# Batch output of a feed-forward stage: scaling on ScalarE, residual sums on GpSimd, and another order of the last tile

**Profiler page.** The page is one execution under the profiler, slowest core; times in us unless marked ns, Lnnn a source line. Parts: engine busy times, 40 slices in busy tenths (PEclk is TensorE's granted clock), DMA queues, the critical chain, the costliest instruction groups (busy, mean ns, idle before and its releaser), DMA issues. The chain is left out here.

```text
span 1812.0 us, 19907 instructions
## 1 busy us (share of the span) xinstructions
PE 1631.3 (90%) x6342; PEld 865.7 (48%) x6342; DVE 1265.4 (70%) x1309; ACT 971.1 (54%) x1099; POOL 1076.4 (59%) x558
## 2 busy tenths in 40 slices
PE   2999989998989998999999998865999899899895
PEld 2433333443333343333343333323788678678674
DVE  5268685666875566676556767632888998998996
ACT  2247674445765345566444767323556556556553
POOL 0036665454655455565455657722887788788784
PEclk8999999999999999999999999877999999999998
DMA  8201020023210013211002201129001111111111
GB/s 290 88 18 30 18 68 21 18 65 99 59 65 7 26 57 95 77 30 47 7 18 88 82 7 36 53 72 348 27 1 70 53 64 71 53 64 71 52 42 70
DMA packets 85060, 114.39 MB, mean 63 GB/s; under 512 B 12242, under 2 KB 45530, under 8 KB 84954
## 3 DMA queue, kind: packets, MB, share of 16 engines
q1 hardware_dynamic: 84954, 113.07, 18.7%
HBM read 70.59 MB, written 42.33 MB: 62 GB/s over the span
## 5 line engine op out<-in xcount | busy, mean ns | idle before, releaser
L593 POOL TENSOR_TENSOR part_sum<-part_sum,probs 128x1024 f32<-128x1024 f32 x192 | 454.0, 2364 | 241.9 <-ACT probs L702 229.3
L1402 PE MATMUL ffn_psum<-x_parts,w 128*128 128x512 f32 x1408 | 363.9, 401 | 40.2 <-DVE yT L1379 20.0
L698 ACT ACTIVATE probs<-score_psum 128x1024 f32<-128x1024 f32 x256 | 249.4, 1023 | 275.9 <-PE score_psum L1048 273.9
L827 DVE TENSOR_TENSOR probs<-probs,max_psum 128x1024 f32<-128x1024 f32 x256 | 299.1, 1209 | 61.9 <-PE max_psum L1066 49.0
L1402 PEld LDWEIGHTS ffn_psum<-x_parts,w 128*128 128x128 f32 x1408 | 263.7, 191 | 116.7 <-DVE yT L1379 37.2
L816 DVE TENSOR_TENSOR run_max<-score_psum,run_max 128x1024 f32<-128x1024 f32 x192 | 234.6, 1222 | 97.6 <-ACT probs L698 90.2
L1048 PE MATMUL score_psum<-qT,kT 64*128 64x512 f32 x1024 | 268.9, 641 | 31.9 <-DVE run_max L816 27.8
L702 ACT ACTIVATE probs<-probs 128x1024 f32<-128x1024 f32 x256 | 262.1, 1060 | 57.5 <-DVE probs L827 54.2
L1004 PE MATMUL general_psum<-probs,v 128*64 128x512 f32 x1024 | 239.9, 611 | 14.1 <-DVE x_out L860 8.1
L589 POOL TENSOR_TENSOR part_sum<-probs 128x1024 f32<-128x1024 f32 x32 | 75.5, 2358 | 265.9 <-PE general_psum L1013 191.1
L1379 DVE SCALAR_TENSOR_TENSOR yT<-ffn_psum,consts,yT 128x1024 f32<-128x1024 f32 x160 | 203.5, 1274 | 5.9 <-PE ffn_psum L1412 5.9
(11 more groups left out here) (102 smaller groups left out, 1914.0 us busy)
## 6 DMA issues: line engine op xcount, KB each, us to landing
x_parts_scratch<-x_parts SPq DMA_DIRECT2D x64, 256.0 KB, 2.8
x_parts<-x_parts_scratch SPq DMA_DIRECT2D x16, 1024.0 KB, 7.0
x_in<-in_L_attn_x_dram SPq DMA_DIRECT2D x48, 256.0 KB, 2.7
ffn_values<-stage SPq DMA_DIRECT2D x33, 256.0 KB, 3.5
w<-ffn_values SPq DMA_DIRECT2D x11, 768.0 KB, 18.9
residual<-in_L_attn_x_dram SPq DMA_DIRECT2D x32, 256.0 KB, 3.5
x_scratch<-x_out SPq DMA_DIRECT2D x32, 256.0 KB, 2.6
residual<-x_scratch SPq DMA_DIRECT2D x32, 256.0 KB, 4.0
```

What stands on the lines that cost most here:

```text
L593: nc.gpsimd.tensor_tensor(part_sum[:], part_sum[:], probs[:, c % 2, t], ALU.add).then_inc(part_sum_step, 1)
L698: nc.scalar.activation(probs[:, c % 2, t], score_psum[:, g % 2], ACT.Copy).then_inc(raw_done, 1)
L827: nc.vector.tensor_tensor(probs[:, c % 2, t], probs[:, c % 2, t], max_psum[:], ALU.add).then_inc(add_done, 1)
L1402: last = nc.tensor.matmul(psum[:, bank, half, :], w[:, i, WHICH[m] * KT + k, :], x_parts[:, x_slot(n, k), part, half * NC:(half + 1) * NC] ...
```

**Starting point.**

| what | value |
|---|---|
| time, median of 3 (lowest, highest) | 1813.72 us (1810.27, 1817.62) |
| profiled execution, its own time | 1813.88 us |
| profiled execution, span | 1812.0 us |
| mean granted TensorE clock | 0.957 |
| TensorE matmuls busy | 1631.3 us, 90% |
| VectorE busy | 1265.4 us, 70% |
| GpSimd busy | 1076.4 us, 59% |
| ScalarE busy | 971.1 us, 54% |

**Computes.**

```python
x = x + attention(layernorm(x))                  # x: 4 x 1024 x 512
z = layernorm(x)
gate, up = split(z @ w_gu.T)                     # 2 * 1408 columns
h = silu(gate) * up
y = h @ w_down.T                                 # 512 columns
out = x + y / sqrt(mean(y * y, axis=-1) + 1e-6)
```

**Change tried.** For batches 0 to 2 the fused scale-and-add on VectorE is split: ScalarE scales the rows in place, GpSimd adds the residual and signals that the row tile can be stored, at the places of the two new lists. The inverse root is taken once for all eight row tiles. For batch 3 ScalarE squares straight from PSUM and VectorE scales and adds from PSUM, with no copy to y between. In the last tile, the up products come with no down products between them, and the product and the low part are taken by VectorE. The constant `minus_half` gets 8 columns, and the attention stage uses its first 4 as before; those lines are left out below.

```diff
@@ -51,9 +51,9 @@
 
 
 SQUARE_AT = ((3, 0), (3, 1), (3, 3), (3, 5), (3, 7), (4, 1), (4, 3), (4, 5))
-EPS_AT = ((3, 4), (4, 0), (4, 2), (4, 7))
-RMS_AT = ((3, 5), (4, 1), (4, 4), (5, 0))
-FINISH_AT = ((4, 1), (4, 5), (5, 1), (5, 3), (5, 5), (6, 1), (6, 3), (6, 5))
+EPS_AT, RMS_AT = (4, 7), (5, 0)
+NORMALISE_AT = ((5, 2), (5, 6), (6, 2), (6, 6), (7, 2), (7, 6), (8, 2), (8, 6))
+RESIDUAL_AT = ((5, 6), (6, 2), (6, 6), (7, 2), (7, 6), (8, 2), (8, 6), (9, 2))
 
 
 class Ring:
@@ -1123,8 +1123,13 @@
                 rows = rows[2:]
                 if rows:
                     continue
+            if n == TILES_F - 1 and m >= GROUPS:
+
+                continue
             if down >= 0:
                 uses += [("down", down, j) for j in ((0, 1) if down % FI == 0 and down and m == 2 else (m // 2,))]
+        if n == TILES_F - 1:
+            uses += [("down", down, j) for j in range(GROUPS // 2, KT)]
     return uses + [("y", BATCH - 1, q) for q in range(Y_PAIRS)]
@@ -1177,9 +1182,17 @@
         square_ready = sem("square_ready")
         mean_ready = sem("mean_ready")
         inv_rms_ready = sem("inv_rms_ready")
+        normalised = sem("normalised")
         out_ready = sem("out_ready")
         out_stored = [sem(f"out_stored{r}") for r in range(ST)]
         block = ctx.enter_context(nc.Block(name="ffn"))
+        LAST = TILES_F - 1
+
+        def rms_count(c, r):
+
+
+            return c + 1 + (r // 2 if c == BATCH - 1 else 0)
+
 
         def done(use):
             return ring.number[use] + 1
@@ -1246,10 +1259,16 @@
 
         @block.gpsimd
         def _(pool):
-            def inverse_rms(c, r):
-                pool.wait_ge(mean_ready, c * Y_PAIRS + r // 2 + 1)
-                nc.gpsimd.tensor_tensor(inv_rms[:, c % 2, r:r + 2], mean_square[:, c % 2, r:r + 2],
-                                        minus_half[:, 0:2], ALU.pow).then_inc(inv_rms_ready, 1)
+            def inverse_rms(c, rows):
+                pool.wait_ge(mean_ready, rms_count(c, rows.start))
+                nc.gpsimd.tensor_tensor(inv_rms[:, c % 2, rows], mean_square[:, c % 2, rows],
+                                        minus_half[:, 0:rows.stop - rows.start], ALU.pow).then_inc(inv_rms_ready, 1)
+
+            def add_residual(c, r):
+                t = c * ST + r
+                pool.wait_ge(normalised, t + 1)
+                pool.wait_ge(residual_loaded[t % 4], 16 * (t // 4 + 1))
+                nc.gpsimd.tensor_tensor(y[:, r, :], y[:, r, :], residual[:, t % 4, :], ALU.add).then_inc(out_ready, 1)
 
             def multiply_h(n):
                 pool.wait_ge(silu_ready, n + 1)
@@ -1277,12 +1296,14 @@
                         wait_emptied(pool, use)
                         nc.gpsimd.tensor_tensor(up_a[:, n % 2], up_a[:, n % 2], up_b[:, n % 2], ALU.add
                                                 ).then_inc(up_sum_ready, 1)
-                        multiply_h(n)
-                    if n // FI and (n % FI, m) in RMS_AT:
-                        inverse_rms(n // FI - 1, 2 * RMS_AT.index((n % FI, m)))
-            low_h(TILES_F - 1)
+                        if n < LAST:
+                            multiply_h(n)
+                    if n // FI and (n % FI, m) == RMS_AT:
+                        inverse_rms(n // FI - 1, slice(0, ST))
+                    if n // FI and (n % FI, m) in RESIDUAL_AT:
+                        add_residual(n // FI - 1, RESIDUAL_AT.index((n % FI, m)))
             for q in range(Y_PAIRS):
-                inverse_rms(BATCH - 1, 2 * q)
+                inverse_rms(BATCH - 1, slice(2 * q, 2 * q + 2))
 
         @block.scalar
         def _(act):
@@ -1298,11 +1319,22 @@
 
             def square_y(c, r):
                 t = c * ST + r
-                wait_emptied(act, ("y", c, r // 2))
+                use = ("y", c, r // 2)
+                if c == BATCH - 1:
+                    act.wait_ge(products_done, done(use))
+                    rows = psum[:, ring.bank[use], r % 2, :]
+                else:
+                    wait_emptied(act, use)
+                    rows = y[:, r, :]
                 if t:
                     act.wait_ge(square_ready, t)
-                nc.scalar.activation(square[:], y[:, r, :], ACT.Square, scale=F ** -0.5,
+                nc.scalar.activation(square[:], rows, ACT.Square, scale=F ** -0.5,
                                      accum_out=square_sum[:, c % 2, r:r + 1]).then_inc(square_ready, 1)
+
+            def normalise(c, r):
+                act.wait_ge(inv_rms_ready, rms_count(c, r))
+                nc.scalar.activation(y[:, r, :], y[:, r, :], ACT.Copy, scale=inv_rms[:, c % 2, r:r + 1]
+                                     ).then_inc(normalised, 1)
 
             def copy_y(c, q):
                 use = ("y", c, q)
@@ -1330,27 +1362,46 @@
                         silu(n)
                     if n // FI and (n % FI, m) in SQUARE_AT:
                         square_y(n // FI - 1, SQUARE_AT.index((n % FI, m)))
-                if use == ("gate_up", TILES_F - 1, 2 * GROUPS - 1):
-                    round_h(TILES_F - 1)
+                    if n // FI and (n % FI, m) in NORMALISE_AT:
+                        normalise(n // FI - 1, NORMALISE_AT.index((n % FI, m)))
+                if use == ("gate_up", LAST, 2 * GROUPS - 1):
+                    round_h(LAST)
                 if use[0] == "y":
-                    copy_y(use[1], use[2])
-                    if use[1] == BATCH - 1:
-                        square_y(use[1], 2 * use[2])
-                        square_y(use[1], 2 * use[2] + 1)
+                    _, c, q = use
+                    if c == BATCH - 1:
+                        square_y(c, 2 * q)
+                        square_y(c, 2 * q + 1)
+                    else:
+                        copy_y(c, q)
 
         @block.vector
         def _(dve):
-            def add_eps(c, r):
-                dve.wait_ge(square_ready, c * ST + r + 2)
-                nc.vector.tensor_scalar(mean_square[:, c % 2, r:r + 2], square_sum[:, c % 2, r:r + 2], RMS_EPS, None,
+            def multiply_h(n):
+                dve.wait_ge(silu_ready, n + 1)
+                dve.wait_ge(up_sum_ready, n + 1)
+                nc.vector.tensor_tensor(up_a[:, n % 2], gate_a[:, n % 2], up_a[:, n % 2], ALU.mult
+                                        ).then_inc(h_ready, 1)
+
+            def low_h(n):
+                dve.wait_ge(h_high_ready, n + 1)
+                dve.wait_ge(products_done, done(("down", n - 2, KT - 1)))
+                nc.vector.tensor_tensor(h_low[:, n % 2], up_a[:, n % 2], h_high[:, n % 2].bitcast(f32), ALU.subtract
+                                        ).then_inc(h_low_ready, 1)
+
+            def add_eps(c, rows):
+                dve.wait_ge(square_ready, c * ST + rows.stop)
+                nc.vector.tensor_scalar(mean_square[:, c % 2, rows], square_sum[:, c % 2, rows], RMS_EPS, None,
                                         ALU.add).then_inc(mean_ready, 1)
 
             def finish(c, r):
                 t = c * ST + r
-                dve.wait_ge(inv_rms_ready, c * Y_PAIRS + r // 2 + 1)
+                use = ("y", c, r // 2)
+                dve.wait_ge(inv_rms_ready, rms_count(c, r))
                 dve.wait_ge(residual_loaded[t % 4], 16 * (t // 4 + 1))
-                nc.vector.scalar_tensor_tensor(y[:, r, :], y[:, r, :], inv_rms[:, c % 2, r:r + 1],
-                                               residual[:, t % 4, :], ALU.mult, ALU.add).then_inc(out_ready, 1)
+                dve.wait_ge(out_stored[r], 16 * c)
+                nc.vector.scalar_tensor_tensor(y[:, r, :], psum[:, ring.bank[use], r % 2, :],
+                                               inv_rms[:, c % 2, r:r + 1], residual[:, t % 4, :], ALU.mult, ALU.add
+                                               ).then_inc(out_ready, 1)
 
             for use in uses:
                 bank = ring.bank[use]
@@ -1364,12 +1415,14 @@
                                                        ALU.mult, ALU.add).then_inc(emptied[bank], 1)
                     if n // FI:
                         c, at = n // FI - 1, (n % FI, m)
-                        if at in EPS_AT:
-                            add_eps(c, 2 * EPS_AT.index(at))
-                        if at in FINISH_AT:
-                            finish(c, FINISH_AT.index(at))
+                        if at == EPS_AT:
+                            add_eps(c, slice(0, ST))
                 if use[0] == "down":
                     _, n, j = use
+                    if use == ("down", LAST - 1, 0):
+                        multiply_h(LAST)
+                    if use == ("down", LAST - 1, 1):
+                        low_h(LAST)
                     dve.wait_ge(products_done, done(use))
                     scale = consts_of["down"](n % FI, j)
                     if n % FI == 0:
@@ -1380,7 +1433,7 @@
                                                             ALU.mult, ALU.add)
                     op.then_inc(emptied[bank], 1)
```

(6 more changed lines are left out.)

**Effect.** The kernel now needs 1.1% less time.

| what | before | after |
|---|---|---|
| time, median of 5 runs each (lowest, highest) | 1815.55 us (1810.27, 1817.62) | 1795.25 us (1792.93, 1796.98) |
| ratio after / before, 95% interval | | 0.9892 (0.9873 to 0.9910) |
| profiled execution, its own time | 1813.88 us | 1795.25 us |
| profiled execution, span | 1812.0 us | 1793.5 us |
| first up sum of the feed-forward stage begins at | 1257.73 us | 1253.78 us |

The kernel became faster by 1.1%. The last two lines matter for reading the traces: of the 18.5 us between the two spans 4.0 lie ahead of the stage that the change touches, and 14.5 in it. Over all seven profiled executions of this study, whose attention stage does the same work, the first up sum begins anywhere from 1253.78 to 1259.17 us, in no order that follows the kernels. So the traces are compared from one up sum to another, and not by their spans.

A forecast was written before the change was run, and what follows sets the result against it. Tiles without output work were taken as paced by TensorE, tiles 4 to 6 as held up by VectorE, and tiles 6 to 8 after the change as paced by GpSimd. 1813.7 - 15 - 5 = 1793.7, say 1794 us; range 1783 to 1806.

The forecast's parts named there:

- the inner batches: Tiles 4 to 6 of batches 1, 2 and 3: a net gain of 5 us per batch, 15 us over three.
- the end: End of the program, the last tile and the finishing of the last batch: together 5 us saved.
- Ceiling: Tiles 4 to 6: three take 43.5 us against 11.1 each without output work; 10.2 us per batch lost.
- Given back: Tiles 6 to 8 get two GpSimd additions each and need 12.1 us; 5 us per batch of the gain lost.
- the last tile: Product and low part on VectorE save about 1.2 us each, gate and up products come earlier; 3 us counted.
- the scale-and-adds behind it: Last batch: squaring from PSUM removes a copy per pair on ScalarE, the last residual load remains; 2 us more.
- The way to the other side: GpSimd additions make tiles 5 to 9 each 2.4 us late, 12 us per batch: 1814 or 1820 us; slower 0.05.

**Why the prediction came true, and where its terms were off.**

The forecast was 1794 us (1783 to 1806); the median was 1795.25. The main cause of the 1.1% is that VectorE's fused scale-and-add, which reads two tensors from SBUF, ran only when GpSimd's operation had ended or made GpSimd wait. In tiles 4 to 6 of batches 1, 2 and 3 that cost most of the 10 us above the normal pace. The forecast had named this place and this operation. With the scale-and-adds moved to later places but left on VectorE the kernel took 1814.3 us, ratio 1.0003: nothing gained. With a sum of the same 128x512 elements at the old places, which reads one tensor instead of two, the three tiles took 36.2 us instead of 43.5. With the change they took 36.3. The Trainium skill, page "SBUF — State Buffer", section "Who interferes with whom", says that a VectorE instruction with two SBUF inputs contends with a GpSimd instruction that reads SBUF; this case's traces agree: such a scale-and-add took 0.74 us alone and up to 2.63 beside GpSimd, and ended 0.54 us after GpSimd's operation.

- **How good the hit is.** That the sum met the time to 1 us is in part luck. Its terms, 15 us for the inner batches and 5 for the end, were measured at 12.4 and 2.0, so at 14.4 us instead of 20; with these the sum would have given 1799 us. The rest of the difference lies outside the stretches that the forecast reasoned about (last point below).
- **Ceiling.** The forecast took 10.2 us per batch as lost in tiles 4 to 6, from 43.5 us against three times 11.1. That held as a ceiling: 7.2 us of them came back in those tiles. A part that the forecast did not name is TensorE's clock. In tile 4 of the kernel before TensorE waited 1.86 us for VectorE, the granted clock then fell to 0.50, and eight matmuls took 3.61 us; with the one-tensor sum in place of the scale-and-add the wait was 0.59 us, the clock stayed at 1.00 and they took 2.12.
- **Given back.** It set 5 us per batch for GpSimd's additions, at 1.2 us each, and for ScalarE. In fact 6.1 were given back: 3.0 us of the 10.2 stayed in tiles 4 to 6, and tiles 7 to 9 became 3.0 slower. An addition took 1.31 us, and tiles 6 to 8 took 12.2 us, as forecast (12.1). With the additions left out only 3.0 us per batch came back. The other 3.0 us were under-sized: 0.5 in tile 4, ahead of all the new work; 1.3 in tile 5, where the inverse root of eight columns (1.66 us on GpSimd, left out of the forecast) and the first scaling stand ahead of the emptying of an up product, for which VectorE waited 2.10 us; 1.1 in tiles 6 to 8, where of the output work only ScalarE's scalings are left, 0.71 us each against the 0.62 forecast; 0.1 in tile 9. These shares are read from the trace; no run took the inverse root and the scalings apart. Net 4.1 us per batch instead of 5, so 12.4 instead of 15.
- **The end.** The forecast counted 5 us: 3 for the last tile and 2 for the scale-and-adds behind it. Measured were 2.0. The wait for the last tile's low part did fall, from 5.91 to 2.67 us, and VectorE's last accumulation ended 2.4 us earlier, measured from the last up sum. The gate and up products did not come earlier, though: the last up sum followed the one before after 10.9 us in both kernels; in both VectorE waited 1.0 us there for ScalarE and not for TensorE. From the start of the last transposes to the end it took 17.0 us before and 17.5 after, so the 2 us forecast for this part did not appear. The first scale-and-add did begin sooner, 4.5 us after the start of the transposes instead of 4.7, although they ran at half clock for their first 3 us (5.29 us in all instead of 3.68). The last residual load was issued 0.4 us sooner too, but took 5.14 us instead of 4.34. In the kernel without the residual additions, whose end is the same, that load took 3.84 us and the part 16.0; with only the inner batches changed, so with the old end, a load of 3.75 us gave 16.4. At equal loads this part of the change is worth about 0.4 us. With the last four residual loads made early, and the transposes at full clock in that execution, the end was 3.1 us shorter.
- **The way to the other side.** A delay of 2.4 us in each of tiles 5 to 9 did not come about: with the change they stood 1.0 to 1.4 us above 11.1, because more than half of the 2.6 us that two additions need fitted into GpSimd's idle time.
- **What the traces do not assign.** The stretches that changed add up to 14.5 us, and the ratio of the medians stands for 19.6 (16.3 to 23.1 of 1815.55 us). Against the kernel's median in a later series, 1813.08 us in 13 runs, the difference would be 17.8. In the two profiles 4.0 us of the 18.5 lie ahead of the changed stage, whose start moved by 5.4 us over seven executions without following the kernels. Whether anything in the change moves that start was not settled. With only the inner batches changed the two ways of counting agree: 14.0 us by the ratio, 13.7 in the traced stage.

**What to carry to other kernels.**

Before adding VectorE's busy time up, look at which of its operations read two tensors from SBUF while GpSimd works: their mean in the trace, here 1.3 us against 0.75 alone, is the price of the pairing and not of the operation, and moving them in time does not lower it (2.05 us on average at the later places). Splitting such an operation so that its parts run on engines with room can pay although the parts cost more together (0.71 + 1.31 us against 0.75). What it gains is bounded by the engine that takes the larger part: here GpSimd had 1.4 us free per tile and was given 2.6.

**What the runs showed of the hardware that was not expected.**

- VectorE's wait for GpSimd also shows in a very small operation with one tensor from SBUF. The epsilon addition on 128x2 values took 1.40 us when it began beside a GpSimd operation on 128x1024 elements, and ended with it, and 0.15 us otherwise, even inside an inverse root of GpSimd on 128x2 values (in the kernel with the one-tensor sums). The group of such additions fell from 625 ns on average to 160 when it was taken once per batch at another place. So reading two tensors is not the only case; what sets this one off was not tested.
- It works both ways. In the kernel before, finishes of 0.74 us began 0.1 to 0.2 us ahead of GpSimd operations that then took 2.85 to 2.91 us instead of 2.41:

```profile
1585.75 2.91 POOL L1257 TENSOR_TENSOR up_a<-gate_a,up_a 128x1024 f32<-128x1024 f32 x1
1588.86 2.85 POOL L1272 TENSOR_TENSOR gate_a<-gate_a,gate_b 128x1024 f32<-128x1024 f32 x1 [0.20 <-PE ffn_psum L1402]
```

```profile
1585.66 0.74 DVE L1352 SCALAR_TENSOR_TENSOR y<-y,inv_rms,residual 128x512 f32<-128x512 f32 x1
1588.70 0.74 DVE L1352 SCALAR_TENSOR_TENSOR y<-y,inv_rms,residual 128x512 f32<-128x512 f32 x1
```

- The inverse root on GpSimd took 0.71 us for 128x2 values (1.16 beside a scale-and-add of VectorE) and 1.66 for 128x8; one of eight columns is cheaper than four of two, but it is one longer wait for whoever is behind it.
- Work done sooner in one place went with a slower clock in the next. In the kernel after the change the last down products began at full clock (1.00 for 1.4 us, then 0.50 for about 3 us) and ended sooner; TensorE then sat idle for 2.64 us, and the transposes ran at a granted clock of 0.50 (1.2 GHz) for their first 3 us. In the kernel with the early residual loads the same down products, after the same idle time (2.68 us against 2.67), ran nearly all at half clock and ended later; TensorE was idle for 1.56 us, and the transposes ran at 1.00 (2.4 GHz) and began at the same distance from the last up sum but one (25.4 us in both). The transposes took 5.29 and 3.68 us. All seven profiled executions fall into these two groups: idle for 2.63 and 2.64 us, transposes in 5.2 and 5.3 us; idle for 1.49 to 1.93 us, transposes in 3.7 us. That the idle time is the cause was not tested.
